# A three-stage transformer kernel on one core: the residual moved between the in-place product and the sum, padding tiles in place of four unrolled units, x copied one tile ahead

## The chip, the cores and the metric

The kernel runs on one NeuronCore of a Trainium2 chip. TensorE (PE) multiplies and transposes into PSUM; its weight loads stand in the profile as PEld. VectorE (DVE), ScalarE (ACT) and GpSimd (POOL) do the elementwise work, SyncE (SP) issues the DMAs. Each engine has its own instruction stream, works it off in order, and waits for the others at counting semaphores. The metric is the device time of one execution in microseconds; shown is the median of several.

## The reference

Input x is 64 sequences of 64 tokens with 128 features, in fp32. A first stage adds a gated cross attention to x. A second stage normalises the result and sends it through six layers, whose output is added with a gate. Each layer is an attention with 16 heads of 64 features and then a gated MLP:

```python
for i in range(DEPTH):                                   # 6
    x = attn_layer(shift_tokens(x), Wqkv[i], q_scale[i], k_scale[i], Wo[i]) + x
    x = ffn_layer(shift_tokens(x), ln_g[i], ln_b[i], W1[i], b1[i], W2[i], b2[i]) + x

def attn_layer(x, Wqkv, qs, ksc, Wo):
    q, k, v = jnp.split(x @ Wqkv, 3, -1)                 # 16 heads of 64 each
    q = l2norm(q) * qs;  k = l2norm(k) * ksc
    q = q * cos * scale + rotate_half(q) * sin * scale
    k = k * cos * inv + rotate_half(k) * sin * inv
    out = local_attention(q, k, v)                       # softmax over a causal window of 32
    return out @ Wo
```

`shift_tokens` takes the second half of the features from the token before.

## The kernel before

The 4096 tokens are 32 tiles of 128 (two sequences each). x of the second stage stays in SBUF, in `xf`, one tile per index. Everything is written engine by engine, each engine's order by hand; nothing is scheduled by a planner. A layer's attention runs over 64 units, a unit being one tile and one half of the heads (8 heads). `step(l, i, k)` on each engine is one turn of a software pipeline: with unit s = 4i + k (n counts the same unit from one over all layers) it finishes unit s, does the softmax of unit s + 1, sums the rotated q and k of unit s + 3 and projects unit s + 4. `run_steps` writes steps 0 to 3 out, loops over steps 4 to 59 four at a time, and writes steps 60 to 63 out; `within` and `after_first` leave out what has no unit at either end.

What belongs to one step, by engine, in the order of the code:

- PE: transposes the probabilities of unit s (`transpose_p`), then q and k of unit s + 1 (`transpose_qk`, its second half after ACT's evacuation of v), multiplies the heads' output of unit s - 1 by Wo (`heads_out`, into Y, a part of PSUM bank 5), in every second step transposes and shifts a tile of x (`transpose_x`, from the copy `xc`), multiplies the probabilities by v, computes the scores of unit s + 1 (`scores`: first two matmuls that lay down the mask, `localb`; they begin a new accumulation in the banks in which Y lies, and so wait for the residual by `a_res`), projects q and k of unit s + 4 (`project`, after the sum of unit s + 3, `a_sum`, has read bank pair QB), transposes the output of unit s, and computes v of unit s + 2.
- DVE: the direct product of unit s + 3 in place in PSUM (`direct`, L1011), the sum with the rotated product (`add_products`, L1020), in every second step the low part of x's split (`split_x`, L995), the residual of unit s - 1 (`residual`, L1037, waits for `a_y` of heads_out), reciprocal and scaling of unit s (L1063, L1065), row maximum and its subtraction for unit s + 1 (L1044, L1050), sum of squares of unit s + 3 (L1031), rotated product of unit s + 4 (L1005, after both squares of ACT).
- ACT: evacuates the transposed probabilities, q and k, in every second step copies x for PE (`copy_x`, L449) and evacuates the transposed x (`evac_x`, L453), squares q, exponential (L468), squares k, evacuates the output (L496) and v (L478).
- POOL: inverse norms and normalisation of each unit, once its sum of squares is there.

The residual of step 0 doesn't exist: unit 0 has none before it. The residual of unit 63 is done behind the loop, and then the MLP runs over eight groups of four tiles.

Of the kernel before, what the change touches and what calls it, by code (L numbers as in the profile page):

```python
# [5 lines left out]
BATCH, SEQ, DM = 64, 64, 128  # L6
P = 128
# [6 lines left out]
PAIRS = HH // 2  # L14
UNITS = 2 * TILES
XW = P + SEQ
XH, XD = 16, DM // 16
XG = 64 // XD
GT = 4
# [18 lines left out]
def gated_flamingo_kernel(nc, x, ctx, mask, g_xattn, g_ffn, W_q, b_q, W_k, b_k, W_v, b_v, W_o, b_o,  # L38
# [13 lines left out]
    with es:  # L52
        def sb(name, shape, dt=fp32):
            return es.enter_context(nc.sbuf_tensor(name, shape, dt))
# [20 lines left out]
        xr = sb("xr", [P, TILES, DM])  # L75
        xf = sb("xf", [P, TILES, DM])

# [124 lines left out]
        def hold(eng, semaphore, value):  # L202


            eng.wait_ge(semaphore, value)
            eng.sem_inc(S("held"), 1)
# [3 lines left out]
        def _(sp):  # L210
# [34 lines left out]
            with sp.Fori(0, DEPTH) as l:  # L245
# [8 lines left out]

                hold(sp, S("a_y"), l * UNITS)
                load_attn(wcur[:, C_QKV:C_WO], Wqkv[one, :, :].rearrange("l p n -> (l p) n"))
# [31 lines left out]
        def _(pool):  # L288
            pool.memset(neghalf[:, :], -0.5).then_inc(S("p_const"), 1)
            pool.memset(ones[:, :], 1.0).then_inc(S("p_const"), 1)  # L290
            pool.memset(v[:, :, :, :, DH:DH + 1], 1.0).then_inc(S("p_const"), 1)
            pool.memset(fhT[:, len(HJ) - 1, :], 1.0).then_inc(S("h_one"), 1)
            pool.memset(xpT[:, :, :, :], 0.0).then_inc(S("pT_cleared"), 1)
            pool.memset(xv[:, :, :, :, :, :], 0.0).then_inc(S("v_cleared"), 1)
            pool.wait_ge(S("p_const"), 3)

# [94 lines left out]
        def _(act):  # L391
            act.wait_ge(const_loaded, 16 * CONST_DMAS)
            act.sem_inc(S("const_done"), 1)
            act.wait_ge(S("p_const"), 3)
            act.activation(tgates[:, :], gates[:, :], ACT.Tanh).then_inc(S("gates_ready"), 1)
# [50 lines left out]
            def copy_x(l, t):  # L446

                act.wait_ge(S("a_xT"), l * TILES + t)
                act.activation(xc[:, :], tile_of(xf, t), ACT.Copy).then_inc(S("a_xc"), 1)  # L449

# [29 lines left out]
            def step(l, i, k):  # L480
                s, n = 4 * i + k, l * UNITS + 4 * i + k + 1
                act.wait_ge(S("a_ptr"), n)
                act.activation(probT[:, :, :], RB[:, 1, :].rearrange("p (r q) -> p r q", q=P), ACT.Copy).then_inc(S("a_probT"), 1)
                if within(i, k, 1):
                    evac_qk(n + 1)
                if within(i, k, 4):
                    if k % 2 == 0:
                        copy_x(l, 2 * i + k // 2 + 2)
                        evac_x(l, 2 * i + k // 2 + 2, k // 2 % 2)
                    squares_q(l, s + 4, k % 2)  # L490
                if within(i, k, 1):
                    exps(n + 1)
                if within(i, k, 4):
                    squares_k(l, s + 4, k % 2)
                act.wait_ge(S("a_otr"), n)
                act.activation(oT[:, :, :], RB[:, 0, :].rearrange("p (r q) -> p r q", q=P), ACT.Copy).then_inc(S("a_oT"), 1)  # L496
                if within(i, k, 2):
                    evac_v(n + 2, k)

            with act.Fori(0, DEPTH) as l:  # L500
# [6 lines left out]
                squares_k(l, 0, 0)  # L507
                evac_x(l, 1, 1)
                squares_q(l, 1, 1, RB, first=True)
                squares_k(l, 1, 1, RB)  # L510
# [41 lines left out]
        def _(pe):  # L552
# [96 lines left out]
            def transpose_x(l, t):  # L649
                pe.wait_ge(S("a_xc"), l * TILES + t + 1)  # L650
                mm(TB[0:64, 0, 0:XW], xc[:, 0:64], identw[:, :])
                mm(TB[64:128, 0, 0:XW], xc[:, 64:128], shiftw[:, :]).then_inc(S("a_xT"), 1)
# [76 lines left out]
            def step(l, i, k):  # L729
# [3 lines left out]
                if within(i, k, 1):  # L733
                    transpose_qk(n + 1, (k + 1) % 2, n + 1)
                if after_first(i, k):
                    heads_out(n - 1, (k + 1) % 2)
                if k % 2 == 0 and within(i, k, 4):
# [13 lines left out]
                if within(i, k, 1):  # L751
                    scores(n + 1, n - 1)
                if within(i, k, 4):
# [12 lines left out]
            with pe.Fori(0, DEPTH) as l:  # L766
# [16 lines left out]
                transpose_qk(l * UNITS + 1, 0, l * UNITS + 2)  # L783
                scores(l * UNITS + 1, l * UNITS)
                pe.wait_ge(S("a_sum"), l * UNITS + 3)
# [4 lines left out]
                def shifted(g):  # L790

                    xg = xf[:, bass.ts(g, GT), :]
                    dst = FX.rearrange("p (t d) -> p t d", t=GT)
                    mm(dst[:, :, 0:64], ident[:, :], xg[:, :, 0:64], stop=False)
                    mm(dst[:, :, 64:DM], shift[:, :], xg[:, :, 64:DM], start=False).then_inc(S("f_xs"), 1)
# [47 lines left out]

                hold(pe, S("a_res"), (l + 1) * UNITS)

# [18 lines left out]
        def _(dve):  # L864
# [104 lines left out]
            def norm_out(t):  # L969

                dve.wait_ge(S("x_rstd2"), t + 1)
                dve.tensor_scalar(tile_of(xf, t), tile_of(xr, t), xmv2[:, 0:1], xrs2[:, :],
                                  ALU.subtract, ALU.mult).then_inc(S("x_out"), 1)
# [58 lines left out]

            def residual(l, n, t):
                dve.wait_ge(S("a_y"), n)

                dve.wait_ge(S("a_res"), n - 1)
                dve.tensor_tensor(tile_of(xf, t), tile_of(xf, t), Y, ALU.add).then_inc(S("a_res"), 1)  # L1037

# [14 lines left out]
            def step(l, i, k):  # L1053
                s, n = 4 * i + k, l * UNITS + 4 * i + k + 1
                if within(i, k, 3):
                    direct(l, s + 3)
                    add_products(l, s + 3, (k + 3) % 2)
                if k % 2 == 0 and within(i, k, 4):
                    split_x(l, 2 * i + k // 2 + 2, k // 2 % 2)
                if after_first(i, k):  # L1060
                    residual(l, n - 1, 2 * i + (k - 1) // 2)
                dve.wait_ge(S("a_pv"), n)
# [12 lines left out]
            with dve.Fori(0, DEPTH) as l:  # L1075
# [56 lines left out]
                def add_out(g):  # L1132
                    dve.wait_ge(S("f_y"), l * GROUPS + g + 1)
                    xg = xf[:, bass.ts(g, GT), :]
                    dve.tensor_tensor(xg, xg, FY.rearrange("p (t d) -> p t d", t=GT), ALU.add).then_inc(S("f_res"), 1)
# [6 lines left out]
                run_steps(dve, l, step, first_group)  # L1142
                residual(l, (l + 1) * UNITS, TILES - 1)
                hold(dve, wm_loaded, (l + 1) * 16 * MLP_DMAS)
# [14 lines left out]
            with dve.Fori(0, GROUPS) as g:  # L1159
                dve.scalar_tensor_tensor(xr[:, bass.ts(g, GT), :], xf[:, bass.ts(g, GT), :], tgates[:, 1:2], xr[:, bass.ts(g, GT), :],  # L1160
                                         ALU.mult, ALU.add).then_inc(S("final_ready"), 1)


def run_steps(eng, l, step, after_last):


    last = UNITS // 4 - 1
    for k in range(4):
        step(l, 0, k)
    with eng.Fori(1, last) as i:  # L1170
        for k in range(4):
            step(l, i, k)
    for k in range(4):
        step(l, last, k)
        after_last(k)


def after_first(i, k):

    return not isinstance(i, int) or 4 * i + k > 0  # L1180

# [82 lines left out]
```

## Time and profile before

| | us |
|---|---|
| median of 3 runs (range) | 4020.34 (4019.94 to 4022.11) |
| the profiled execution | 4018.08 |
| its span in the trace | 4016.2 |
| PE busy | 3412.5 (85%) |
| DVE busy | 3347.9 (83%) |
| POOL busy | 2258.2 (56%) |
| ACT busy | 1971.3 (49%) |

The span is the time from the first to the last instruction of the trace; the profiled execution's own time has 1.9 us around it. The busy shares are means over the first stage (to about 362 us) and six layers of some 607 us each. A busy PE isn't PE at its peak, since matmuls overlap and their ends are modelled. The chain of work that ended last lies by 34% on DVE, 32% on PE and 16% on ACT.

### The profile page before, as it was taken

To read this page: it belongs to the slowest core of one execution; us is meant where nothing else is said; L and a number is where in the kernel's file an instruction comes from. 1 tells how busy PE (TensorE), PEld (TensorE's weight loads), DVE (VectorE), ACT (ScalarE), POOL (GpSimd) and SP (SyncE) were. 2 spreads that over 40 slices of the span, in tenths; PEclk is the share of its full clock that TensorE was granted. 3 is DMA by queue.
4 is the path that set the end of the run, shared out by engine and by line. 5 is a ranking of instruction groups with operands and counts; after the bars stand their busy time and mean duration, and the time that the engine had idled before them with its cause. 6 is when DMAs were issued, how large, how long until landed. Compare 5 with 4: busy or idle time off the path is not lost.

```text
span 4016.2 us, 117349 instructions
## 1 busy us (share of the span) xinstructions
PE 3412.5 (85%) x46276; PEld 2796.0 (70%) x46276; DVE 3347.9 (83%) x4946; ACT 1971.3 (49%) x3942; POOL 2258.2 (56%) x1502
## 2 busy tenths in 40 slices
PE   4776888888888888888888888888888888888888
PEld 3555777766777766777776777776677776677776
DVE  4887999976999976999985999985999985999985
ACT  2333555543555543555553555553555553555553
POOL 2334666654666654666663566663666663666662
PEclk8887999999999998999998999999999998999998
DMA  1000000000000000000000000000000000000000
GB/s 40 7 7 29 1 0 0 0 11 18 1 0 0 0 0 28 1 0 0 0 0 28 1 0 0 0 0 28 1 0 0 0 0 28 1 0 0 0 0 21
DMA packets 41739, 25.72 MB, mean 6 GB/s; under 512 B 18316, under 2 KB 40080, under 8 KB 40848
## 3 DMA queue, kind: packets, MB, share of 16 engines
q1 hardware_dynamic: 41616, 23.99, 2.1%
q8 instruction: 88, 1.44, 0.1%
q14 instruction: 35, 0.29, 0.0%
HBM read 21.88 MB, written 2.10 MB: 6 GB/s over the span
## 4 chain that ended last, share of the span: by engine, by line
DVE 34%; PE 32%; ACT 16%; issue 15%; DVEq 1%; SPq 0%; POOL 0%; ACTq 0%; DMA 0%; POOLq 0%
PE banks L554 30%; DVE banks L1011 12%; DVE t L1005 12%; ACT sq L460 5%; ACT prob L468 5%; ACT sq L464 5%; DVE xf L1037 2%; PE banks L608 1%; DVE xs_lo L995 1%; DVE t L1020 1%; DVE x_l L927 1%; DVE x_nm L914 1%; DVEq L1037 0%; PE banks L800 0%; DVE ssq L1031 0%
## 5 line engine op out<-in xcount | busy, mean ns | idle before, releaser
L354 POOL TENSOR_TENSOR rinv<-rinv,neghalf 128x16 f32<-128x16 f32 x384 | 1123.7, 2926 | 32.0
L460 ACT ACTIVATE sq<-banks 128x512 f32<-128x512 f32 x384 | 229.6, 598 | 1280.1 <-PE banks L554 1280.1
L364 POOL TENSOR_TENSOR qk<-t,rinv 128x1024 f32<-128x1024 f32 x384 | 730.3, 1902 | 31.8 <-DVE t L1020 2.2
L352 POOL TENSOR_SCALAR rinv<-ssq 128x16 f32<-128x16 f32 x384 | 96.0, 250 | 1080.5 <-DVE ssq L1031 1080.5
L554 PE MATMUL banks<-wqkv_hi,xs_hi 128*128 128x512 f32 (+1 forms) x1536 | 599.5, 390 | 39.9 <-DVE t L1020 37.4
L554 PE MATMUL banks<-wqkv_hi,xs_lo 128*128 128x512 f32 (+1 forms) x1536 | 529.6, 345 | 20.6 <-DVE xs_lo L995 20.6
L554 PE MATMUL banks<-wqkv_lo,xs_hi 128*128 128x512 f32 (+1 forms) x1536 | 527.2, 343 | 0.0
L1005 DVE TENSOR_TENSOR t<-banks,tab 128x1024 f32<-128x1024 f32 x384 | 470.1, 1224 | 60.1 <-ACT sq L464 14.4
L1020 DVE TENSOR_TENSOR t<-banks,t 128x1024 f32<-128x1024 f32 x384 | 470.4, 1225 | 39.3
L686 PE MATMUL banks<-ident,qk 128*128 128x128 f32 x3072 | 482.3, 281 | 17.2 <-ACT v L478 2.5
L1011 DVE TENSOR_TENSOR banks<-banks,tab 128x1024 f32<-128x1024 f32 x384 | 473.2, 1232 | 13.2
L1031 DVE TENSOR_REDUCE ssq<-sq 128x16 f32<-128x1024 f32 x384 | 464.1, 1208 | 17.2 <-ACT sq L464 17.2
L473 ACT ACTIVATE qkT<-banks 128x512 f32<-128x512 f32 x768 | 426.4, 625 | 2.8 <-PE banks L686 2.8
L686 PEld LDWEIGHTS banks<-ident,qk 128*128 128x128 f32 x3072 | 344.3, 141 | 105.1 <-ACT v L478 103.7
L554 PE MATMUL banks<-wcur,oT 128*128 128x128 f32 x3072 | 412.4, 278 | 4.1 <-ACT oT L496 4.1
L554 PE MATMUL banks<-localb,identb 128*128 128x256 bf16 x768 | 151.0, 278 | 294.4 <-DVE xf L1037 294.4
L554 PEld LDWEIGHTS banks<-wcur,oT 128*128 128x128 f32 x3072 | 378.3, 194 | 6.3 <-ACT oT L496 6.0
L1044 DVE TENSOR_REDUCE negmax<-banks 128x8 f32<-128x512 f32 x384 | 265.6, 692 | 111.1 <-PE banks L554 110.9
L554 PEld LDWEIGHTS banks<-wqkv_hi,xs_hi 128*128 128x128 f32 x1536 | 294.6, 192 | 90.4 <-DVE t L1020 39.4
L554 PEld LDWEIGHTS banks<-wqkv_hi,xs_lo 128*128 128x128 f32 x1536 | 293.7, 191 | 60.2 <-DVE xs_lo L995 24.5
L554 PEld LDWEIGHTS banks<-wqkv_lo,xs_hi 128*128 128x128 f32 x1536 | 295.8, 193 | 18.4
L554 PEld LDWEIGHTS banks<-localb,identb 128*128 128x128 bf16 x768 | 44.2, 97 | 345.2 <-DVE xf L1037 344.3
(122 smaller groups left out, 6741.6 us busy)
## 6 DMA issues: line engine op xcount, KB each, us to landing
wcur<-in_L_ffn_Wqkv_dram SPq DMA_DIRECT2D x6, 1536.0 KB, 6.4
wcur<-in_L_ffn_Wo_dram SPq DMA_DIRECT2D x6, 512.0 KB, 7.3
xr<-in_x_dram SPq DMA_DIRECT2D x4, 512.0 KB, 6.6
ctxs<-in_ctx_dram SPq DMA_DIRECT2D x32, 64.0 KB, 1.7
out_dram<-xr SPq DMA_DIRECT2D x8, 256.0 KB, 2.4
wcur<-in_L_ffn_W_dram SPq DMA_DIRECT2D x6, 341.0 KB
wcur<-in_L_ffn_W_dram SPq DMA_DIRECT2D x6, 128.0 KB
wcur<-in_L_ffn_b_dram SPq DMA_DIRECT2D x30, 0.5 KB
```

Of the source, the lines that this page charges most:

```text
L354: pool.tensor_tensor(rinv[:, k, :, :], rinv[:, k, :, :], neghalf[:, :].rearrange("p (a b) -> p a b", a=2), ALU.pow).then_inc(S("a_rinv"), 1)
L364: pool.tensor_tensor(qk[:, k, :, :, :], t1[:, k, :, :, :], rinv[:, k, :, :].unsqueeze(3).to_broadcast([P, 2, HH, DH]), ALU.mult).then_inc( ...
L460: act.activation(sq[:, k, 0, :, :], src[:, 0, :].rearrange("p (h d) -> p h d", d=DH), ACT.Square).then_inc(S("a_sq_q"), 1)
L464: act.activation(sq[:, k, 1, :, :], src[:, 1, :].rearrange("p (h d) -> p h d", d=DH), ACT.Square).then_inc(S("a_sq_k"), 1)
L473: act.activation(qkT[:, a, :, :], TB[:, a, :].rearrange("p (r q) -> p r q", q=P), ACT.Copy).then_inc(S("a_qT" if a == 0 else "a_kT"), 1)
L554: return pe.matmul(dst, a, b, start=start, stop=stop, skip_group_check=True)
L686: m = pe.transpose(TB[:, a, P * r:P * r + P], qk[:, k, a, 2 * r:2 * r + 2, :].rearrange("p h d -> p (h d)"), ident[:, :])
L1005: dve.tensor_tensor(dst, pair[:, :, ::-1, :], by, ALU.mult).then_inc(S("a_prod"), 1)
L1011: dve.tensor_tensor(whole, whole, tab[:, 0:2, :, :].rearrange("p a h d -> p (a h d)"), ALU.mult).then_inc(S("a_direct"), 1)
L1020: dve.tensor_tensor(t1[:, k, :, :, :].rearrange("p a h d -> p (a h d)"), src.rearrange("p a n -> p (a n)"), t2[:, k, :, :, :].rearrange("p ...
L1031: dve.tensor_reduce(ssq[:, k, :, :], sq[:, k, :, :, :], AX.X, ALU.add).then_inc(S("a_ssq"), 1)
L1044: dve.tensor_reduce(negmax[:, :, :], SC, AX.X, ALU.max, negate=True).then_inc(S("a_max"), 1)
```

## The change

Three edits, and what they need:

1. In DVE's step the residual stands between the direct product and the sum, where it stood behind the sum and the split.
2. Step 0 now also has a heads_out and a residual, so that all steps up to 59 have the same form and the loop of `run_steps` covers steps 0 to 59. Its heads_out multiplies what lies in oT (zeros at first, later the last unit's of the layer before), and its residual is added to a padding tile: `xf` has a tile more at either end, all of its indices move by one, and `oT` and the two padding tiles are set to zero at the start by POOL. The counters `a_y` and `a_res` count 65 per layer (`OUTS`).
3. ACT copies the next tile of x behind the evacuation of the present one, not the present one just ahead of it; the counter `a_xc` counts one more per layer (`COPIES`).

```diff
+OUTS = UNITS + 1
+COPIES = TILES + 1
...
-        xf = sb("xf", [P, TILES, DM])
+        xf = sb("xf", [P, TILES + 2, DM])
...
-                hold(sp, S("a_y"), l * UNITS)
+                hold(sp, S("a_y"), l * OUTS)
...
+            pool.memset(oT[:, :, :], 0.0).then_inc(S("p_const"), 1)
+            for pad in (0, TILES + 1):
+                pool.memset(xf[:, pad, :], 0.0).then_inc(S("p_const"), 1)
...
             def copy_x(l, t):
 
                 act.wait_ge(S("a_xT"), l * TILES + t)
-                act.activation(xc[:, :], tile_of(xf, t), ACT.Copy).then_inc(S("a_xc"), 1)
+                act.activation(xc[:, :], tile_of(xf, t + 1), ACT.Copy).then_inc(S("a_xc"), 1)
...
                 if within(i, k, 4):
                     if k % 2 == 0:
-                        copy_x(l, 2 * i + k // 2 + 2)
                         evac_x(l, 2 * i + k // 2 + 2, k // 2 % 2)
+                        if within(i, k, 6):
+                            copy_x(l, 2 * i + k // 2 + 3)
                     squares_q(l, s + 4, k % 2)
...
                 evac_x(l, 1, 1)
+                copy_x(l, 2)
                 squares_q(l, 1, 1, RB, first=True)
...
             def transpose_x(l, t):
-                pe.wait_ge(S("a_xc"), l * TILES + t + 1)
+                pe.wait_ge(S("a_xc"), l * COPIES + t + 1)
...
                     transpose_qk(n + 1, (k + 1) % 2, n + 1)
-                if after_first(i, k):
-                    heads_out(n - 1, (k + 1) % 2)
+                heads_out(n - 1, (k + 1) % 2)
                 if k % 2 == 0 and within(i, k, 4):
...
                 if within(i, k, 1):
-                    scores(n + 1, n - 1)
+                    scores(n + 1, l * OUTS + 4 * i + k + 1)
...
-            def residual(l, n, t):
-                dve.wait_ge(S("a_y"), n)
-
-                dve.wait_ge(S("a_res"), n - 1)
-                dve.tensor_tensor(tile_of(xf, t), tile_of(xf, t), Y, ALU.add).then_inc(S("a_res"), 1)
+            def residual(l, u, t):
+                dve.wait_ge(S("a_y"), l * OUTS + u + 1)
+
+                dve.wait_ge(S("a_res"), l * OUTS + u)
+                dve.tensor_tensor(tile_of(xf, t + 1), tile_of(xf, t + 1), Y, ALU.add).then_inc(S("a_res"), 1)
...
                 if within(i, k, 3):
                     direct(l, s + 3)
+                residual(l, s, 2 * i + (k - 1) // 2)
+                if within(i, k, 3):
                     add_products(l, s + 3, (k + 3) % 2)
                 if k % 2 == 0 and within(i, k, 4):
                     split_x(l, 2 * i + k // 2 + 2, k // 2 % 2)
-                if after_first(i, k):
-                    residual(l, n - 1, 2 * i + (k - 1) // 2)
                 dve.wait_ge(S("a_pv"), n)
...
     last = UNITS // 4 - 1
-    for k in range(4):
-        step(l, 0, k)
-    with eng.Fori(1, last) as i:
+    with eng.Fori(0, last) as i:
         for k in range(4):
             step(l, i, k)
```

On DVE, in the loop, a step without a split stands like this before; t is the product or sum in SBUF, banks PSUM, xf the residual's target:

```order
L1005 TENSOR_TENSOR t<-banks,tab 128x1024 [waits a_sq_k,a_sq_q]
L1011 TENSOR_TENSOR banks<-banks,tab 128x1024 [waits a_prod]
L1018 REGISTER_ALU
L1020 TENSOR_TENSOR t<-banks,t 128x1024 [waits a_direct,a_qk]
L1037 ISA [waits a_res,a_y]
L1037 TENSOR_TENSOR xf<-xf,banks 128x128
L1063 RECIPROCAL rl<-banks 128x8 [waits a_pv]
L1065 TENSOR_TENSOR o<-banks,rl 128x2x4x64 [waits a_rl]
```

and after:

```order
L1011 TENSOR_TENSOR t<-banks,tab 128x1024 [waits a_sq_k,a_sq_q]
L1017 TENSOR_TENSOR banks<-banks,tab 128x1024 [waits a_prod]
L1040 ISA
L1043 ISA [waits a_res,a_y]
L1043 TENSOR_TENSOR xf<-xf,banks 128x128
L1024 REGISTER_ALU
L1026 TENSOR_TENSOR t<-banks,t 128x1024 [waits a_direct,a_qk]
L1069 RECIPROCAL rl<-banks 128x8 [waits a_pv]
L1071 TENSOR_TENSOR o<-banks,rl 128x2x4x64 [waits a_rl]
```

The residual (L1037 before, L1043 after) with its wait for `a_res` and `a_y` has moved ahead of the sum (L1020, L1026); the sum's own wait for `a_direct` now stands behind it.

On ACT, in a step with x, the rows behind the evacuation of q and k (qkT) before; xc is the copy of x for PE, xs_hi the evacuated x:

```order
L473 ACTIVATE qkT<-banks 128x512 [waits a_trq]
L473 ACTIVATE qkT<-banks 128x512 [waits a_trk]
L448 ISA
L449 ISA [waits a_xT]
L449 ACTIVATE xc<-xf 128x128
L452 REGISTER_ALU
L453 ACTIVATE xs_hi<-banks 128x192 [waits a_xT]
L457 ISA
```

and after:

```order
L478 ACTIVATE qkT<-banks 128x512 [waits a_trq]
L478 ACTIVATE qkT<-banks 128x512 [waits a_trk]
L457 REGISTER_ALU
L458 ACTIVATE xs_hi<-banks 128x192 [waits a_xT]
L453 REGISTER_ALU
L454 ISA [waits a_xT]
L454 ACTIVATE xc<-xf 128x128
L462 ISA
```

The copy (L449, L454) has moved behind the evacuation of x (L453, L458) and is that of the tile to come.

On PE, step 0 of a layer before, ahead of the loop; q and k are transposed from qk, x from xc:

```order
L686 MATMUL banks<-ident,qk 128x128 [waits a_qk]
L686 MATMUL banks<-ident,qk 128x128 x3
L686 MATMUL banks<-ident,qk 128x128 [waits a_vs]
L686 MATMUL banks<-ident,qk 128x128 x3
L650 REGISTER_ALU [waits a_qT]
L554 MATMUL banks<-identw,xc 64x192 [waits a_xc]
```

and after, inside the loop:

```order
L693 MATMUL banks<-ident,qk 128x128 [waits a_qk]
L693 MATMUL banks<-ident,qk 128x128 x3
L693 MATMUL banks<-ident,qk 128x128 [waits a_vs]
L693 MATMUL banks<-ident,qk 128x128 x3
L561 MATMUL banks<-wcur,oT 128x128 [waits a_oT]
L561 MATMUL banks<-wcur,oT 128x128 x3
L657 ISA [waits a_qT]
L561 MATMUL banks<-identw,xc 64x192 [waits a_xc]
```

The matmuls of heads_out (wcur with oT) now stand between q and k and x in step 0 too.

## Rows read from the trace of the kernel before

**Rows 1.** One stretch by engine: length; busy PE, PEld, DVE, ACT, POOL; clock; DMA.
```profile
1030.05:1477.70 447.65, 398.64 (x5867) 327.49 (x5865) 412.17 (x534) 243.09 (x507) 286.37 (x169) 1.00 0.00 0
```

**Rows 2.** Waits of that stretch: us in total, times, longest.
```profile
PE banks L554 <- DVE xf L1037: 43.6, 56, 1.0
...
DVE negmax L1044 <- PE banks L554: 16.7, 56, 0.3
```

**Rows 3.** Timeline of DVE over two steps: start, us, line, operation.
```profile
1087.22 1.23 DVE L1020 TENSOR_TENSOR t<-banks,t 128x1024 f32<-128x1024 f32 x1
...
1090.51 0.69 DVE L1050 TENSOR_TENSOR prob<-banks,negmax 128x512 f32<-128x512 f32 x1
...
1092.45 1.22 DVE L1005 TENSOR_TENSOR t<-banks,tab 128x1024 f32<-128x1024 f32 x1
1093.71 1.23 DVE L1011 TENSOR_TENSOR banks<-banks,tab 128x1024 f32<-128x1024 f32 x1
1095.05 1.23 DVE L1020 TENSOR_TENSOR t<-banks,t 128x1024 f32<-128x1024 f32 x1
1096.19 0.35 DVE L995 TENSOR_TENSOR xs_lo<-banks,xs_hi 128x192 fp32r<-128x192 f32 x1
1096.45 0.28 DVE L1037 TENSOR_TENSOR xf<-xf,banks 128x128 f32 x1
1096.65 0.20 DVE L1063 RECIPROCAL rl<-banks 128x8 f32<-128x8 f32 x1
1096.88 0.69 DVE L1065 TENSOR_TENSOR o<-banks,rl 128x512 f32<-128x512 f32 x1
1097.87 0.69 DVE L1044 TENSOR_REDUCE negmax<-banks 128x8 f32<-128x512 f32 x1 [0.30 <-PE banks L554]
1098.60 0.69 DVE L1050 TENSOR_TENSOR prob<-banks,negmax 128x512 f32<-128x512 f32 x1
```

**Rows 4.** Timeline of PE over the same two steps.
```profile
1088.70 0.39 PE L554 MATMUL banks<-localb,identb 128*128 128x256 bf16 x2 [0.97 <-DVE xf L1037]
...
1089.64 0.50 PE L554 MATMUL banks<-wqkv_hi,xs_hi 128*128 128x512 f32 x1
...
1093.87 1.06 PE L554 MATMUL banks<-wcur,oT 128*128 128x128 f32 x8
...
1095.51 0.70 PE L554 MATMUL banks<-v,probT 64*64 64x65 f32 x32
```

**Rows 5.** Timeline of ACT over the same two steps.
```profile
1091.23 0.63 ACT L468 ACTIVATE prob<-prob 128x512 f32<-128x512 f32 x1
...
1092.72 0.60 ACT L478 ACTIVATE v<-banks 128x512 f32<-128x512 f32 x1
...
1094.63 0.35 ACT L449 ACTIVATE xc<-xf 128x128 f32 x1
```

**Rows 6.** Timeline of all engines at the end of a layer.
```profile
1483.21 1.06 PE L554 MATMUL banks<-wcur,oT 128*128 128x128 f32 x8
...
1484.30 0.29 DVE L1037 TENSOR_TENSOR xf<-xf,banks 128x128 f32<-128x128 f32 x1 [2.15 <-PE banks L554]
```

**Rows 7.** Timeline of all engines in step 0 of the same layer.
```profile
1000.01 0.38 PE L554 MATMUL banks<-identw,xc 128*64 128x192 f32 x1 [0.93 <-ACT xc L449]
...
1000.14 1.23 DVE L1020 TENSOR_TENSOR t<-banks,t 128x1024 f32<-128x1024 f32 x1
...
1001.78 0.69 DVE L1065 TENSOR_TENSOR o<-banks,rl 128x512 f32<-128x512 f32 x1
...
1002.39 0.68 DVE L1044 TENSOR_REDUCE negmax<-banks 128x8 f32<-128x512 f32 x1
```

**Rows 8.** Timeline of POOL at the start of the program.
```profile
0.86 0.53 POOL L292 MEMSET fhT<- 128x512 f32 x1
```

**Rows 9.** DMA queues between 500 and 880 us: packets, MB, share.
```profile
q8 instruction: 2, 0.03, 0.0%
```

**Rows 10.** Waits of the whole execution: us in total, times, longest.
```profile
DVE tab L1080 <- issue: 26.9, 5, 5.7
```

More of the change, by code:

```diff
@@ L294, in _ @@
             pool.memset(xv[:, :, :, :, :, :], 0.0).then_inc(S("v_cleared"), 1)
-            pool.wait_ge(S("p_const"), 3)
+            pool.wait_ge(S("p_const"), 6)
             def inverse_deviation(rs, var, eps, rstd, t):
@@ L393, in _ @@
             act.sem_inc(S("const_done"), 1)
-            act.wait_ge(S("p_const"), 3)
+            act.wait_ge(S("p_const"), 6)
             act.activation(tgates[:, :], gates[:, :], ACT.Tanh).then_inc(S("gates_ready"), 1)
@@ L783, in _ @@
                 transpose_qk(l * UNITS + 1, 0, l * UNITS + 2)
-                scores(l * UNITS + 1, l * UNITS)
+                scores(l * UNITS + 1, l * OUTS)
                 pe.wait_ge(S("a_sum"), l * UNITS + 3)
@@ L790, in shifted @@
                 def shifted(g):
-                    xg = xf[:, bass.ts(g, GT), :]
+                    xg = xf[:, bass.ds(GT * g + 1, GT), :]
                     dst = FX.rearrange("p (t d) -> p t d", t=GT)
@@ L842, in _ @@
                 hold(pe, S("w1_split"), l + 1)
-                hold(pe, S("a_res"), (l + 1) * UNITS)
+                hold(pe, S("a_res"), (l + 1) * OUTS)
                 def shifted_next(g):
@@ L971, in norm_out @@
                 dve.wait_ge(S("x_rstd2"), t + 1)
-                dve.tensor_scalar(tile_of(xf, t), tile_of(xr, t), xmv2[:, 0:1], xrs2[:, :],
+                dve.tensor_scalar(tile_of(xf, t + 1), tile_of(xr, t), xmv2[:, 0:1], xrs2[:, :],
                                   ALU.subtract, ALU.mult).then_inc(S("x_out"), 1)
@@ L1133, in add_out @@
                     dve.wait_ge(S("f_y"), l * GROUPS + g + 1)
-                    xg = xf[:, bass.ts(g, GT), :]
+                    xg = xf[:, bass.ds(GT * g + 1, GT), :]
                     dve.tensor_tensor(xg, xg, FY.rearrange("p (t d) -> p t d", t=GT), ALU.add).then_inc(S("f_res"), 1)
@@ L1142, in _ @@
                 run_steps(dve, l, step, first_group)
-                residual(l, (l + 1) * UNITS, TILES - 1)
+                residual(l, UNITS, TILES - 1)
                 hold(dve, wm_loaded, (l + 1) * 16 * MLP_DMAS)
@@ L1159, in _ @@
             with dve.Fori(0, GROUPS) as g:
-                dve.scalar_tensor_tensor(xr[:, bass.ts(g, GT), :], xf[:, bass.ts(g, GT), :], tgates[:, 1:2], xr[:, bass.ts(g, GT), :],
+                dve.scalar_tensor_tensor(xr[:, bass.ts(g, GT), :], xf[:, bass.ds(GT * g + 1, GT), :], tgates[:, 1:2], xr[:, bass.ts(g, GT), :],
                                          ALU.mult, ALU.add).then_inc(S("final_ready"), 1)
@@ L1175, in run_steps @@
         after_last(k)
-def after_first(i, k):
-    return not isinstance(i, int) or 4 * i + k > 0
 def run_x_steps(eng, step):
```

## The prediction

> **What bounds the kernel now.** I read the time by stretches first, then the waits of one stretch, then the timeline of two steps on three engines. Nearly all time lies in six equal layers, and in each of them in a loop over units. Between 1030.05 and 1477.70 us of one layer the granted clock is 1.00 (the 2.4 GHz level), DVE is busy for 412.17 of 447.65 us and PE for 398.64 [rows 1]. Two units take 7.83 + 8.09 us (below), so the stretch holds 56.2 of them at 7.96, of which DVE works 7.33 and PE 7.09. No engine is full: a loop of waits through several engines sets the pace, with DVE close behind it.
>
> The waits name it: PE stood 43.6 us, 56 times, before the mask matmuls of the scores until DVE's residual; and DVE stood 16.7 us, 0.30 in each of 56 steps, before the row maximum until PE's scores [rows 2]. DVE's timeline shows a step in its order: rotated product (L1005), direct product in place (L1011), sum (L1020), in every second step the split of x (L995), residual (L1037), reciprocal, o, row maximum, subtraction, sum of squares. From sum to sum, 1087.22 to 1095.05, it is 7.83 us (a plain step); from subtraction to subtraction, 1090.51 to 1098.60, 8.09 us (a step with a split) [rows 3]. The residual is late only because it stands behind the sum, with which it has nothing to do: heads_out, whose result it adds, began at 1093.87 and took 1.06, done at 1094.93 [rows 4], while the residual started at 1096.45. Until then PE can't start the scores (0.97 us idle in a plain step), and behind the scores in PE's order stands the projection, 0.94 us later (1088.70 to 1089.64) [rows 4]. So the loop that ends last runs: residual, scores, projection, squares and exponential on ACT, rotated product, direct product, sum, residual.
>
> **The residual ahead of the sum.** I follow a plain step from the start of the subtraction as zero. ACT's exponential starts at 0.72 (1090.51 to 1091.23), then come the second squares, oT, and v at 2.21 (1092.72) [rows 5]; heads_out ends at 4.42 (1094.93). None of this waits for anything that the change delays, so these offsets stay. DVE starts the rotated product at 1.94 and the direct product at 3.20. By DVE's own order the residual could follow 1.14 later, as one instruction follows another without a wait (sum to split, 1095.05 to 1096.19), at 4.34 [rows 3]. But heads_out ends at 4.42; so it will wait a little, in the place where the sum used to wait for the direct product. That old wait shows too: 1.34 us from direct product to sum, 0.20 more than without one [rows 3].
>
> How long heads_out's end takes to reach the residual inside the loop is not shown. From below 0.03: at the end of a layer heads_out ended at 1484.27 and the residual started at 1484.30 [rows 6]. From above 0.10, the gap from the direct product's end (1093.71 + 1.23 = 1094.94) to the sum (rounded) [rows 3]; three of the loop's four steps have a separate waiting instruction ahead of the residual, as the order above shows for one. I take 0.08, nearer to that: residual at 4.50. From residual to sum: below 0.20, as from residual to reciprocal (1096.45 to 1096.65); above its whole 0.28 and another wait of 0.10, 0.38. I take 0.20, because the direct product is done by then: sum at 4.70. Then the old spacing: reciprocal 1.14 later (5.84), o 0.23 later (6.07), row maximum 0.61 later (6.68), which it takes where the maximum needn't wait (1001.78 to 1002.39) [rows 7], and the subtraction 0.73 later (1097.87 to 1098.60), at 7.41. A split adds 0.26 (1096.19 to 1096.45): 7.67.
>
> Is anything else late by then? The residual is done at 4.78. PE starts the weighted values at about 4.42 (in a step with x's transposition 0.58 after heads_out's end, at 5.00), needs 0.70 for them [rows 4], and so isn't held by the residual; the scores end at 5.12 + 0.94 = 6.06 (6.64), ahead of the row maximum at 6.68 (6.94). The projection starts there, or when the sum is done at 4.70 + 1.23 + 0.04 = 5.97. From the projection's start to the rotated product it was 2.81 us (1089.64 to 1092.45) [rows 3, 4], so ACT's squares allow the next rotated product at 6.06 + 2.81 - 7.41 = 1.46 (1.78), before the 1.94 that the exponential allows. PE's 7.09 busy us a unit fit as well, and POOL waits for DVE in every unit.
>
> So a step takes 7.41 in place of 7.83 and 7.67 in place of 8.09: 0.42 saved. Steps 1 to 60 of a layer have both a sum and a residual: 60 x 0.42 = 25.2 us. In steps 61 to 63 nothing is reordered.
>
> **Padding tiles.** Step 0 gets a heads_out and a residual that it didn't have. On PE the 1.06 us nearly fit into 0.93 us in which it waited for the copy of x [rows 7]; that copy is ready now. Heads_out would then end near 1000.01 - 0.93 + 1.06 = 1000.14, the residual start at 1000.22 and the sum at 1000.42 in place of 1000.14: 0.3 later. Six times 25.2 - 0.3 = 24.9 is 149 us. The three new memsets run on POOL in the first microseconds, beside one of 0.53 us that starts at 0.86 [rows 8], while the other engines wait for the constants: nothing.
>
> **x copied a tile ahead.** The transposition of x no longer waits for ACT's copy, which ran from 1094.63 for 0.35 us [rows 5], to 1094.98, just behind heads_out's end (1094.93). That is some 0.1 us of PE in every second step, off the path, which goes from heads_out to the residual: nothing. Its new place on ACT, behind the evacuation of x, is ahead of squares that wait for the projection anyway.
>
> **Four units no longer written out.** The same instructions run inside the loop; what it adds is one more jump back per layer. What a jump costs stands in two places. The loop's own dozen jumps between 500 and 880 us go with 2 packets of the instruction queue in all [rows 9], and no step differs from the others of its kind; the jump of the layer loop costs DVE 26.9 us in 5 times, 5.4 each, under "issue" [rows 10]. I take nothing, since it is the same loop; the other end is 6 x 5.4 = 32 us. The Trainium skill ("Runtime: NRT & Kernel Launch", section Instruction fetch mechanics) speaks against this edit: a taken branch to code outside the fetched window stalls for a fetch, which is why full unrolling is preferred. The layer loop's rows agree with it, the inner loop's show nothing of it; by the rule, at the layer loop's price, the sum would be 117 us saved, by the rows 149.
>
> **The sum.** The profiled execution took 4018.08 us, 1.9 more than its span of 4016.2; less 149 that is 3869. The median of the runs, 4020.34, stands 2.3 higher, so the forecast is 3871 us.
>
> **Rivals.**
> - *DVE's order alone sets the pace* (heads_out is in time): residual at 4.34, sum at 4.54, steps of 7.25 and 7.51. 60 x 0.58 - 0.3 is 34.5 a layer: 3813 us. Against it stands heads_out's end at 4.42.
> - *Only the row maximum's wait goes*, 0.30 of the 0.42: the residual keeps its place in DVE's time, not hidden in the sum's wait. 6 x (60 x 0.30 - 0.3) = 106: 3914 us. Both unknowns at their upper ends (sum at 4.90, 0.22 saved) give 3943, both at the lower (4.65, 0.47) 3853.
> - *The stall only moves to the sum*: the projection waits for it as long as it waited for residual and scores. No change, 4020 us. For that the projection would have to start at 7.83 + 1.94 - 2.81 = 6.96, 1.0 us later than I find the sum done.
> - *Heads_out comes late*, and the waiting residual holds up sum, reciprocal and all that is behind them on DVE: slower. In the layer's tail the residual did stand 2.15 us for heads_out [rows 6]; so much in every step puts it at 6.49 in place of 4.50, 1.99 - 0.42 = 1.57 lost per step, 565 us: 4585. It decides from 0.42 us. Against it: in the tail DVE has no products to do and comes early, rather than PE late.
> - *The loop's jump starts to cost* what the layer loop's does, because its code lies elsewhere now: 14 jumps in 6 layers at 5.4 us are 454, so 4325 us; it turns gain into loss from 149 / 84 = 1.8 us a jump. Against it: the jumps cost nothing before. The skill's rule named above would make it possible.
>
> **How the numbers follow.** The forecast's mechanism 0.68, DVE alone 0.08, only the row maximum 0.14: together 0.90 faster. No change (within 0.2%, 8 us, about what a measurement of this kernel can tell from none) 0.04. Heads_out late 0.03, jumps 0.03: slower 0.06. The range leaves out the slow cases, the unchanged one and most of DVE alone; it takes in the lower unknowns, the rival of 3914 and part of the upper unknowns: 3828 to 3925.
>
> **What would show it.** Right: the mask matmuls no longer wait for the residual, the row maximum waits for nothing, steps alternate near 7.41 and 7.67 us, the residual waits for heads_out by about 0.1 us, and the projection starts about when the sum ends. Wrong: a residual that waits 0.4 us and more; a gap in every fourth step; more than 1.5 us from direct product to sum; an exponential later than 0.72 us behind the subtraction, which would mean that the projection and its squares end last. What can spoil the number most easily is that short wait for heads_out: 0.1 us there is 36 us.

## The result, and the profile after

The changed kernel takes 3859.57 us (median of 4 runs, 3855.53 to 3861.27) against 4020.61 before (4 runs beside it): a ratio of 0.9598, 95% interval 0.9581 to 0.9614. The forecast was 3871 us. Its profiled execution took 3861.27 us with a span of 3859.0, 157.2 less than before.

DVE's timeline over a step with a split and a plain one, in the same layer as [rows 3] (start, us, line, operation; L1056 is the subtraction, L1017 the direct product, L1043 the residual, L1026 the sum, L1001 the split):

```profile
1061.44 0.69 DVE L1056 TENSOR_TENSOR prob<-banks,negmax 128x512 f32<-128x512 f32 x1
...
1063.39 1.23 DVE L1011 TENSOR_TENSOR t<-banks,tab 128x1024 f32<-128x1024 f32 x1
1064.65 1.23 DVE L1017 TENSOR_TENSOR banks<-banks,tab 128x1024 f32<-128x1024 f32 x1
1066.02 0.29 DVE L1043 TENSOR_TENSOR xf<-xf,banks 128x128 f32 x1
1066.22 1.22 DVE L1026 TENSOR_TENSOR t<-banks,t 128x1024 f32<-128x1024 f32 x1
1067.36 0.35 DVE L1001 TENSOR_TENSOR xs_lo<-banks,xs_hi 128x192 fp32r<-128x192 f32 x1
1067.62 0.20 DVE L1069 RECIPROCAL rl<-banks 128x8 f32<-128x8 f32 x1
1067.86 0.69 DVE L1071 TENSOR_TENSOR o<-banks,rl 128x512 f32<-128x512 f32 x1
1068.46 0.68 DVE L1050 TENSOR_REDUCE negmax<-banks 128x8 f32<-128x512 f32 x1
1069.18 0.69 DVE L1056 TENSOR_TENSOR prob<-banks,negmax 128x512 f32<-128x512 f32 x1
...
1073.76 0.29 DVE L1043 TENSOR_TENSOR xf<-xf,banks 128x128 f32 x1
...
1076.65 0.69 DVE L1056 TENSOR_TENSOR prob<-banks,negmax 128x512 f32<-128x512 f32 x1
```

The residual stands between direct product and sum, and the row maximum (L1050) waits for nothing, where it waited 0.30 us in each step [rows 2, 3]. From subtraction to subtraction it is 7.74 us with a split (8.09 before) and 7.47 without (7.83). The residual starts 4.58 us behind the subtraction (1061.44 to 1066.02; 1069.18 to 1073.76), and the sum 0.20 behind that.

PE over the first of these steps: the second half of the transposed q and k, heads_out, the mask matmuls of the scores, the projection:

```profile
1064.31 0.66 PE L693 MATMUL banks<-ident,qk 128*128 128x128 f32 x4 [0.37 <-ACT v L483]
1064.80 1.06 PE L561 MATMUL banks<-wcur,oT 128*128 128x128 f32 x8
...
1066.89 0.39 PE L561 MATMUL banks<-localb,identb 128*128 128x256 bf16 x2
...
1067.84 0.50 PE L561 MATMUL banks<-wqkv_hi,xs_hi 128*128 128x512 f32 x1
```

The mask matmuls no longer wait for the residual (0.97 us before in the plain step of [rows 4]). Heads_out ends at 1065.86, 4.42 us behind the subtraction as before, and the residual follows 0.16 later. What ends last ahead of it is ACT's evacuation of v: PE stands 0.37 us for it. In the list of waits of one stretch (1000 to 1400 us; us in total, times, longest) the entries of [rows 2] are gone, and these two stand in it now:

```profile
ACT prob L473 <- DVE prob L1056: 20.9, 53, 0.5
PE banks L693 <- ACT v L483: 19.3, 53, 0.4
```

The stretch itself shows what that does to the engines (window, length, busy PE, PEld, DVE, ACT, POOL, clock, DMA):

```profile
1020.00:1400.00 380.00, 359.79 (x5237) 292.43 (x5239) 362.78 (x478) 221.57 (x453) 255.24 (x151) 1.00 0.00 0
```

PE is busy for 95% of it (359.79 of 380) and DVE for 95%, where they were at 89% and 92% [rows 1].

Of the two steps with a split, one is shorter than the other. DVE in the third step of the loop's four (subtraction, residual, next subtraction):

```profile
985.76 0.69 DVE L1056 TENSOR_TENSOR prob<-banks,negmax 128x512 f32<-128x512 f32 x1
...
990.21 0.29 DVE L1043 TENSOR_TENSOR xf<-xf,banks 128x128 f32 x1
...
993.37 0.69 DVE L1056 TENSOR_TENSOR prob<-banks,negmax 128x512 f32<-128x512 f32 x1
```

Here the residual starts 4.45 behind the subtraction, 0.03 behind heads_out's end, and the step with its split takes 7.61 us.

There is a second gain, at the start of the layers. DVE before, at the table product (L1080) with which a layer starts, and the split behind it:

```profile
973.30 2.29 DVE L1080 TENSOR_TENSOR tab<-rot,wcur 128x2048 f32<-128x2048 f32 x1 [5.29 <-issue]
975.82 0.36 DVE L995 TENSOR_TENSOR xs_lo<-banks,xs_hi 128x192 fp32r<-128x192 f32 x1 [0.23 <-DVE tab L1080]
```

and after, with the last addition of the MLP (L1141) ahead of the table product (L1086):

```profile
945.75 0.69 DVE L1141 TENSOR_TENSOR xf<-xf,banks 128x512 f32<-128x512 f32 x1 [1.25 <-PE banks L561]
946.49 2.29 DVE L1086 TENSOR_TENSOR tab<-rot,wcur 128x2048 f32<-128x2048 f32 x1
949.94 0.36 DVE L1001 TENSOR_TENSOR xs_lo<-banks,xs_hi 128x192 fp32r<-128x192 f32 x1 [1.16 <-ACT xs_hi L458]
```

DVE stood 5.29 us under "issue" there, which is time in which it waited for nothing that the profile shows; now the table product follows at once, 0.74 us after the addition started. The instruction queues show the same, before (packets, MB, share):

```profile
q8 instruction: 88, 1.44, 0.1%
q14 instruction: 35, 0.29, 0.0%
```

and after:

```profile
q8 instruction: 70, 1.15, 0.1%
q14 instruction: 9, 0.07, 0.0%
```

Taken apart by the starts of the subtraction in all six layers:

| part | before | after | six layers, measured | forecast |
|---|---|---|---|---|
| steps 1 to 60 of a layer | 477.24 | 454.21 | -138.2 | -151.2 |
| step 0 | 8.64 to 8.82 | 9.14 to 9.60 | +4.1 | +1.8 |
| from step 60 over the MLP to the next layer's step 0, 5 times | 120.5 to 122.1 | 116.1 to 117.4 | -22.9 | 0 |
| what is left at both ends | | | -0.2 | 0 |
| span | 4016.2 | 3859.0 | -157.2 | -149.4 |

### The profile page after: what moved, and what is told of

Same layout as the page of the kernel before. It is cut to its first block, busy times and chain, and to the rows that moved or that the text cites. A ratio compares the mean times of both kernels' runs of the same rounds, so it can differ in the third digit from the quotient of the medians.

```text
span 3859.0 us, 118356 instructions
## 1 busy us (share of the span) xinstructions
PE 3443.6 (89%) x46324; PEld 2804.3 (73%) x46324; DVE 3316.0 (86%) x4952; ACT 2005.9 (52%) x3948; POOL 2268.8 (59%) x1505
## 3 DMA queue, kind: packets, MB, share of 16 engines
q8 instruction: 70, 1.15, 0.1%
## 4 chain that ended last, share of the span: by engine, by line
DVE 33%; PE 31%; issue 17%; ACT 16%; DVEq 2%; SPq 0%; POOL 0%; ACTq 0%; DMA 0%; POOLq 0%
PE banks L561 21%; DVE t L1026 10%; DVE prob L1056 7%; DVE negmax L1050 7%; PE banks L693 7%; ACT v L483 5%; ACT sq L469 5%; ACT oT L502 4%; DVE xs_lo L1001 1%; DVE rl L1069 1%; PE banks L615 1%; ACT prob L473 1%; DVE x_l L933 1%; DVE x_nm L920 1%; DVE o L1071 1%
## 5 line engine op out<-in xcount | busy, mean ns | idle before, releaser
L1017 DVE TENSOR_TENSOR banks<-banks,tab 128x1024 f32<-128x1024 f32 x384 | 473.2, 1232 | 13.2
L1037 DVE TENSOR_REDUCE ssq<-sq 128x16 f32<-128x1024 f32 x384 | 464.2, 1209 | 18.8 <-ACT sq L469 18.8
L1026 DVE TENSOR_TENSOR t<-banks,t 128x1024 f32<-128x1024 f32 x384 | 467.9, 1218 | 1.0
L473 ACT ACTIVATE prob<-prob 128x512 f32<-128x512 f32 x384 | 242.6, 632 | 217.3 <-DVE prob L1056 217.3
L561 PE MATMUL banks<-v,probT 64*64 64x65 f32 x12288 | 267.3, 224 | 13.5 <-ACT probT L488 13.5
L561 PEld LDWEIGHTS banks<-v,probT 64*64 64x64 f32 x12288 | 214.3, 133 | 88.4 <-issue 64.5
```

Source lines behind the costliest of these rows:

```text
L473: act.activation(prob[:, :, :, :], prob[:, :, :, :], ACT.Exp).then_inc(S("a_exp"), 1)
L561: return pe.matmul(dst, a, b, start=start, stop=stop, skip_group_check=True)
L1017: dve.tensor_tensor(whole, whole, tab[:, 0:2, :, :].rearrange("p a h d -> p (a h d)"), ALU.mult).then_inc(S("a_direct"), 1)
L1026: dve.tensor_tensor(t1[:, k, :, :, :].rearrange("p a h d -> p (a h d)"), src.rearrange("p a n -> p (a n)"), t2[:, k, :, :, :].rearrange("p ...
L1037: dve.tensor_reduce(ssq[:, k, :, :], sq[:, k, :, :, :], AX.X, ALU.add).then_inc(S("a_ssq"), 1)
```

## The experiments

The theory after this: the residual's new place gives some 138 us, by ending the wait of the scores for it; a new chain through ACT's evacuation of v and heads_out now sets the step; and 23 us come from DVE's shorter code at the start of the layers. The rivals: that the second gain belongs to the residual or to PE's code; that the copy of x counts; that the new wait is due to something other than heads_out.

**The order alone.** The kernel before, with one edit:

```diff
                 if within(i, k, 3):
                     direct(l, s + 3)
+                if after_first(i, k):
+                    residual(l, n - 1, 2 * i + (k - 1) // 2)
+                if within(i, k, 3):
                     add_products(l, s + 3, (k + 3) % 2)
                 if k % 2 == 0 and within(i, k, 4):
                     split_x(l, 2 * i + k // 2 + 2, k // 2 % 2)
-                if after_first(i, k):
-                    residual(l, n - 1, 2 * i + (k - 1) // 2)
```

> The kernel before with the residual moved ahead of the sum and nothing else: no padding tiles, steps 0 to 3 written out, x copied where it was. Theory: the move alone gives the shorter steps (about 23 us a layer, 138 in all), while the start of each layer keeps its stall on DVE ahead of the table product (5.4 us, 5 times): about 3882 us. Rival: the gain at the start of the layers comes from the residual's place too, or the shorter steps need the other two edits: 3860 us, or well above 3900.

Measured: 3886.76 us, ratio 0.9672 (0.9656 to 0.9688). Steps 1 to 60 take 455.4 us, 1.2 more than in the changed kernel, all of it in the first step of the loop's four (7.84 against 7.74 us), where this version has two waiting instructions ahead of the residual. Step 0 is back at 8.64 in half of the layers, and the stall at the table product is there (26.5 us in 5 times). So the order makes 131 us by itself (6 x 21.9), and nothing of what happens between the layers; the other 7 of the 138 are that first step, which waits less in the changed kernel.

**The loop without the order.** The changed kernel with the residual back behind sum and split:

```diff
                 if within(i, k, 3):
                     direct(l, s + 3)
-                residual(l, s, 2 * i + (k - 1) // 2)
-                if within(i, k, 3):
                     add_products(l, s + 3, (k + 3) % 2)
                 if k % 2 == 0 and within(i, k, 4):
                     split_x(l, 2 * i + k // 2 + 2, k // 2 % 2)
+                residual(l, s, 2 * i + (k - 1) // 2)
```

> The changed kernel with the residual back behind the sum and the split; padding tiles, loop over steps 0 to 59 and the early copy of x stay. Theory: steps as before (7.83 and 8.09 us), no stall of DVE at the start of the layers, so 23 us less than before: about 3998 us, up to 4002 if step 0 loses a little. Rival: the shorter code saves nothing by itself: 4020 us.

Measured: 4001.24 us, ratio 0.9952 (0.9936 to 0.9969). Steps 1 to 60 are those of before to the hundredth (477.24), step 0 takes 9.24 to 9.69 us, and the stall at the table product is gone. So the loop over steps 0 to 59 is worth 19 us with its padding steps paid.

**Whose code it is.** `run_steps` gets an argument, and one engine writes steps 0 to 3 out ahead of its loop as before:

```diff
-    with eng.Fori(0, last) as i:
+    for k in range(4 * first):
+        step(l, 0, k)
+    with eng.Fori(first, last) as i:
```

On DVE alone (`first` is 1 there, 0 elsewhere):

> The changed kernel with steps 0 to 3 of a layer written out ahead of the loop on DVE alone; the other engines keep the loop over steps 0 to 59, and the order of the work is the same on all engines. Theory: the stall at the start of the layers belongs to the length of DVE's own code, so it comes back, 5 times 4 to 5 us: about 3882 us. Rival: it belongs to PE's code, which lost the most, or to all together: 3860 us.

Measured: 3877.49 us, ratio 0.9646 (0.963 to 0.9662). On PE alone:

> The changed kernel with steps 0 to 3 written out ahead of the loop on PE alone, DVE and the others as changed. Theory: the stall at the start of the layers hangs on DVE's code alone, so it stays away although PE's code is as long as before: 3860 us. Rival: PE's code length counts as well: up to 3882.

Measured: 3856.99 us, ratio 0.9595 (0.9579 to 0.9611). The wait at the table product with DVE written out:

```profile
DVE tab L1086 <- issue: 26.3, 5, 5.4
```

and its instruction queues:

```profile
q8 instruction: 70, 1.15, 0.1%
q14 instruction: 35, 0.29, 0.0%
```

The queues with PE written out:

```profile
q8 instruction: 88, 1.44, 0.2%
q14 instruction: 9, 0.07, 0.0%
```

Queue 14 goes with DVE's code (35 packets when it is long, 9 when not), queue 8 with PE's (88 and 70). DVE's code brings the stall back and 18 us with it. In the trace the five stretches between the layers are 20.9 us longer than in the changed kernel, and the attention's steps some 4 us shorter in all, most of it in step 0. PE's code goes through 70 packets either way, and 18 more of them cost nothing: its rival falls.

**How long is too long.** In the trace DVE's records of one layer, each loop counted once, are 304 before, 316 with DVE written out, 248 after. Two versions repeat DVE's wait for the MLP weights at the end of the attention, where DVE is idle, 4 and 16 times:

```diff
-                hold(dve, wm_loaded, (l + 1) * 16 * MLP_DMAS)
+                for _ in range(5):
+                    hold(dve, wm_loaded, (l + 1) * 16 * MLP_DMAS)
```

> The changed kernel with DVE's wait for the MLP weights repeated four more times in each layer, at a place where DVE is idle anyway. In the trace DVE's records of one layer, each loop counted once, are 304 before (with the stall) and 248 after (without); here 252. Theory: the stall at the layer's start depends on how long DVE's code of a layer is, with its edge somewhere between 248 and 304; 252 is still under it: 3860 us, no stall. Rival: the length isn't what counts but the steps written out: 3860 too, so this run is the partner of the next.

Measured: 3858.97 us, ratio 0.96 (0.9584 to 0.9616), 252 records, no stall. With `range(17)`:

> The same with sixteen more, 264 records in a layer, each of some 0.05 us in DVE's idle time. Theory: if the edge lies between 252 and 264 the stall of 5.4 us is back, 5 times, for about 18 us as with DVE's steps written out: 3878 us; if it lies above, 3860. Rival: it hangs on the written-out steps themselves, or on DVE's jump target: 3860 us.

Measured: 3878.52 us, ratio 0.9648 (0.9632 to 0.9664), 264 records, and the wait is back, with nothing written out:

```profile
DVE tab L1086 <- issue: 26.1, 5, 5.7
```

So the layer's length is enough, and here its edge lies between 252 and 264 records. Whether the edge stays there when a layer's code begins at another address was not tried.

**The copy of x.** The changed kernel with the copy in its old place:

```diff
-COPIES = TILES + 1
+COPIES = TILES
...
                     if k % 2 == 0:
+                        copy_x(l, 2 * i + k // 2 + 2)
                         evac_x(l, 2 * i + k // 2 + 2, k // 2 % 2)
-                        if within(i, k, 6):
-                            copy_x(l, 2 * i + k // 2 + 3)
...
                 evac_x(l, 1, 1)
-                copy_x(l, 2)
```

> The changed kernel with ACT's copy of x back in its old place, for the present tile and ahead of the evacuation. Theory: heads_out and the residual stand ahead of the transposition that needs the copy, so it is off the path: 3860 us, within 4. Rival: the 0.1 us per second step that PE waits for the copy counts: 6 x 30 x 0.1 = 18 more, about 3878 us.

Measured: 3858.86 us, ratio 0.9602 (0.9586 to 0.9618); steps 1 to 60 take 454.17 us, as with the early copy. It is off the path.

**The wait of the residual.** The changed kernel without the residual's second wait:

```diff
             def residual(l, u, t):
                 dve.wait_ge(S("a_y"), l * OUTS + u + 1)
-
-                dve.wait_ge(S("a_res"), l * OUTS + u)
```

> The changed kernel without the residual's second wait, the one for DVE's own residual before (a_y implies it, since PE lays the mask only behind that residual). In three of the four steps of the loop a waiting instruction of its own still stands ahead of the residual, now with one semaphore. Theory: the 0.16 us from heads_out's end to the residual come from that separate instruction, whatever it waits for: 3860 us, steps of 7.74, 7.47, 7.61, 7.47 us. Rival: they come from the second semaphore: 0.13 less in 45 steps of each layer, 35 us: about 3825.

Measured: 3857.21 us, ratio 0.9598 (0.9582 to 0.9615); the four steps take 7.74, 7.47, 7.61 and 7.47 us, unchanged. So the second semaphore costs nothing. What the three slower steps have in common is that the wait stands in an instruction of its own ahead of the residual, as the rows of the order showed for one of them; in the third step the residual carries its wait for heads_out itself. The version with DVE's steps 0 to 3 written out changes that form and leaves the work and its order: there the residual carries the wait in all four of these steps, and it starts 0.04 us behind heads_out's end in each, in every layer, where the changed kernel shows 0.16 to 0.18 us in steps 0, 1 and 3. Heads_out and the residual in step 3 with DVE written out:

```profile
997.79 1.06 PE L561 MATMUL banks<-wcur,oT 128*128 128x128 f32 x8
998.88 0.29 DVE L1043 TENSOR_TENSOR xf<-xf,banks 128x128 f32<-128x128 f32 x1
```

That the order alone, with two such instructions in its first step, was another 0.10 us slower there points the same way.

**What holds heads_out.** The changed kernel with two neighbours on ACT swapped, which takes the new wait away by making v earlier:

```diff
+                if within(i, k, 2):
+                    evac_v(n + 2, k)
                 act.wait_ge(S("a_otr"), n)
                 act.activation(oT[:, :, :], RB[:, 0, :].rearrange("p (r q) -> p r q", q=P), ACT.Copy).then_inc(S("a_oT"), 1)
-                if within(i, k, 2):
-                    evac_v(n + 2, k)
```

> The changed kernel with two neighbours swapped on ACT: the evacuation of v ahead of that of the output (oT). Theory: the residual now waits for heads_out, which waits for the second half of the transposed q and k, which waits for v at 2.21 us; with v at 1.74 heads_out ends near 3.95 instead of 4.42 and the residual no longer waits, so DVE's own order sets the pace, steps of 7.25 and 7.51 us: 70 us less, about 3790. Rival: heads_out then waits for oT, or PE comes out of its own work no earlier: 3860 us.

Measured: 3783.59 us, ratio 0.9415 (0.9399 to 0.9431). DVE in a plain step (subtraction, direct product, residual, sum, next subtraction):

```profile
1065.25 0.69 DVE L1056 TENSOR_TENSOR prob<-banks,negmax 128x512 f32<-128x512 f32 x1
...
1068.45 1.23 DVE L1017 TENSOR_TENSOR banks<-banks,tab 128x1024 f32<-128x1024 f32 x1
1069.60 0.28 DVE L1043 TENSOR_TENSOR xf<-xf,banks 128x128 f32 x1
1069.79 1.23 DVE L1026 TENSOR_TENSOR t<-banks,t 128x1024 f32<-128x1024 f32 x1
...
1072.49 0.69 DVE L1056 TENSOR_TENSOR prob<-banks,negmax 128x512 f32<-128x512 f32 x1
```

ACT in it (exponential, v, oT):

```profile
1065.98 0.63 ACT L473 ACTIVATE prob<-prob 128x512 f32<-128x512 f32 x1 [0.52 <-DVE prob L1056]
...
1066.99 0.59 ACT L483 ACTIVATE v<-banks 128x512 f32<-128x512 f32 x1
1067.47 0.60 ACT L504 ACTIVATE oT<-banks 128x512 f32<-128x512 f32 x1
```

and PE (transposed q and k, heads_out):

```profile
1067.15 1.13 PE L693 MATMUL banks<-ident,qk 128*128 128x128 f32 x8
1068.13 1.15 PE L561 MATMUL banks<-wcur,oT 128*128 128x128 f32 x8
```

V comes at 1.74 us behind the subtraction, heads_out ends at 4.03 (1068.13 + 1.15 = 1069.28), and the residual starts at 4.35, 1.15 behind the direct product, which is DVE's own order. Steps take 7.24 and 7.50 us. That is the rival "DVE's order alone" of the prediction, brought about by another edit: 4.34 and 7.25 and 7.51 stand in it. Both steps with a split take the same 7.50 us here, though one of them stands right behind the loop's jump back, so the rival "the loop's jump starts to cost" falls too.

With the residual's single wait as well:

> Both together: v evacuated ahead of oT, and the residual with one wait. Theory: the residual is no longer late, so its wait costs nothing in either form: the same as with v ahead of oT alone, about 3790 us. Rival: the second semaphore costs DVE time even where it doesn't wait: up to 0.1 us in 60 steps of 6 layers, 36 us less than that.

Measured: 3782.72 us, ratio 0.9411 (0.9396 to 0.9427). The same: where nothing is waited for, the form of the wait is free. These two versions beat both kernels, the changed one by some 76 us.

## Why the prediction was right, and where it was not

- *What bounds the kernel*: right. The order alone makes 131 us and ends exactly the waits that [rows 2] name.
- *The residual ahead of the sum*: the mechanism was right, its size not quite. The failing term is "I take 0.08, nearer to that: residual at 4.50". Heads_out did end at 4.42, the residual came at 4.58 in three of four steps and at 4.45 in one. The lower bound of 0.03 is what the third step shows, where the residual carries its wait; the upper bound of 0.10 was too low for the other three, 0.16. A step saves 0.384 on average in place of 0.42, 13 us in all. From residual to sum 0.20 was right, as were the spacings behind it.
- *Padding tiles*: the sign was right, its working was not. Step 0 loses 0.3 to 1.0 us, not 0.3 alone, 2 us more in all than forecast. PE's transposes of q and k ahead of heads_out took 1.82 us in the layer of the rows below (1.13 to 1.30 in the loop), and heads_out ended at 974.94, 5.90 behind the subtraction, where one layer's row, from 6 us at a granted clock of 0.67 (994.46 to 1000.46 before the change), had let me expect 5.68. The residual followed at 975.11. PE in that step 0 (q and k, heads_out):

```profile
972.22 1.82 PE L693 MATMUL banks<-ident,qk 128*128 128x128 f32 x8
973.88 1.06 PE L561 MATMUL banks<-wcur,oT 128*128 128x128 f32 x8
```

and the windows ahead of it and around it (columns as above):

```profile
963.00:969.00 6.00, 1.99 (x37) 1.35 (x36) 5.86 (x6) 0.67 (x2) 5.84 (x4) 0.78 0.00 0
969.00:975.00 6.00, 6.00 (x28) 4.89 (x28) 3.15 (x4) 3.50 (x6) 1.93 (x2) 0.60 0.00 0
```

The granted clock was 0.60 there, which is mostly the lower of the two levels (1.2 GHz); in the 6 us before, PE had been busy for 1.99. Without that level the padding's matmuls cost nothing. In one layer of the version with four more waits, whose step 0 is the same, the clock was higher (a window, then q and k and heads_out on PE):

```profile
1549.00:1555.00 6.00, 6.00 (x63) 4.49 (x63) 3.53 (x6) 3.83 (x8) 1.99 (x2) 0.78 0.01 3
1551.95 1.04 PE L693 MATMUL banks<-ident,qk 128*128 128x128 f32 x8
1552.82 1.06 PE L561 MATMUL banks<-wcur,oT 128*128 128x128 f32 x8
```

The subtraction started at 1549.09 there, heads_out was done 4.79 behind it and didn't hold the residual, and step 0 took 8.65 us, as before the change. All versions with the new order and DVE's loop over steps 0 to 59 say the same: in the 15 layers in which the lower level ended at most 3.4 us behind the subtraction, step 0 took 8.31 to 8.65 us, in the 33 in which it ended 3.8 us behind it or later 8.77 to 9.64.

- *x copied a tile ahead*: nothing, right, and shown.
- *Four units no longer written out*: "I take nothing" is the step that failed, by 23 us. I looked at what one more jump of the inner loop could cost, and had the row with the larger number before me: the layer loop's own jump, 26.9 us in 5 times [rows 10]. I used it only as a price for more jumps. That it could go away, because the layer's code becomes shorter, was not among the rivals. The two packets of [rows 9] are on queue 8, which the runs put down to PE; DVE's queue moved none in that stretch. What the runs showed in its place: DVE's code of a layer became short enough for the layer loop's jump, and the wait at that jump and 26 of the 35 packets of DVE's instruction queue went away with it. The Trainium skill ("Runtime: NRT & Kernel Launch", section Instruction fetch mechanics) says that a taken branch to code outside the fetched window stalls for a fetch. The trace agrees with that, but it spoke for the change here, not against it: by the rule as the prediction used it 117 us would have been saved, 161 were measured, and the measurement decides. The Trainium skill, in the same section, gives such an engine room for 512 instructions, refilled in blocks of 256. Counting a record of the trace as an instruction, the edge measured here, between 252 and 264, lies near one such block; why it lies there no run shows.
- *The number*: 13 and 2 us too much, 23 too little: 3871 came within 12 us partly because the misses have opposite signs. Without the fetch it would have been 3883, inside the range as well.

## What to carry to other kernels

An operation that waits in an engine's queue behind one it has nothing to do with is found by comparing when its inputs were done with when it started; before moving it, follow the chain that will end last afterwards, since it may be one step from being removed as well (here two neighbours on ACT, 76 us). When an "issue" wait stands at a loop's jump, count the instructions of the loop's body: shortening it can take the wait away, and lengthening it by a dozen instructions can bring it back, as 252 and 264 records did here. A wait that turns real cost more here when it was held by an instruction of its own (0.16 us) than when the instruction that needs it carried it (0.04). And a step that runs while TensorE's clock may be at either level is best read in several layers or runs before its time is put down to an edit.

## What the runs showed of the hardware

- DVE's jump back over a layer of 264 to 316 records waited about 5.3 us each time, over 239 to 252 not at all; its instruction queue moved 35 packets in the first case and 9 or 10 in the second, of 8 KB each (0.29 MB / 35).
- PE's instruction queue moved 70 or 88 packets of 16 KB (1.15 MB / 70) in the versions looked at, with no difference in time.
- From the end of heads_out to the residual it took 0.04 us where the residual carried the wait (0.03 by the rounded rows), 0.16 to 0.18 where an instruction ahead of it did, the latter with one semaphore or two, and 0.27 where two waiting instructions did (the order alone, first step of the loop's four).
- The 8 transposes of q and k in step 0 took 1.82 us on PE where the granted clock was 0.60 over 6 us, and 1.04 us where the lower level had ended before they began (0.78 over 6 us).
